# A pre-norm decoder layer: cross attention with folded weights, self attention by row groups

## What was changed

- Cross attention: `fold_qk` forms Wk_h Wq_h^T and `fold_vo` forms Wv_h Wo_h per head on the chip. The context is multiplied by them, so the normed tokens are the queries themselves, and the attention's result is already projected. `cross_queries` and `cross_project` are gone, and with them the padded copies of keys, values and transposed weights.
- Self attention: the masked copies of q (`qG`) are gone. Each head group is scored from its 32 rows, two units in turn (`score_pair`), and shift and exponential take both units in one instruction. In `attend` the transposed exponentials are the stationary operand, the values (18 columns, a column of ones per head among them) the moving one; the result is divided per token and head, and transposed (`transpose_o`).
- The first norm runs in quarters of the tokens; the value bias goes into the output row bias (`row_bias`).
- The router takes its two weights by tanh of half the logits' difference, not by exp.
- The order of every engine's list is new, written out call by call.

The diff, cut:

```diff
-MISC = (["ln1_0", "k_0", "q_0", "k_1", "q_1", "ln1_1", "v_0", "cv_0", "cv_1", "k_2", "q_2", "v_1",
...
+MISC = ["ln1_0", "row", "ln1_1", "k_0", "q_0", "k_1", "q_1", "kx_0", "v_0", "kx_1", "kx_2", "ln1_2", "pv_0",
+        "k_2", "ln1_3", "q_2", "k_3", "q_3", "pv_1", "v_1", "to_1", "kx_3", "to_0", "kx_4", "kx_5", "kx_6",
...
-        sbank = lambda u: bank[u % 3]
+        sbank = lambda u: bank[u % 4 if u < NU1 else (u - NU1) % 3]
...
             load_x(0)
-            load("xk", xwk_sb[0:DC, :], xw_k)
             load("aw", attn_raw, attn_w.rearrange("p k d -> p (k d)")[:, 0:5 * D])
+            load("xk", wk_raw, xw_k)
+            load("xq", wq_raw, xw_q)
             load_x(1)
...
...
+            def copy_kx(i):
+                h, hf = i % H2, i // H2
+                ps, free = misc_read(act, f"kx_{i}")
+                nc.scalar.copy(Kx[:, hf * BPH:(hf + 1) * BPH, h * S:(h + 1) * S],
+                               ps[:, :].rearrange("p (b t) -> p b t", t=S)).then_inc(free, 1)
+            def copy_vw(b):
+                ps, free = misc_read(act, f"vw_{b}")
+                nc.scalar.copy(VW[:, b, :], ps[:, :]).then_inc(free, 1)
+            def at_float16():
+                act.wait_ge(at_full, 1)
                 for j in range(2):
+                    nc.scalar.activation(at16[0:DC, 0, j], bank[4 + j][0:DC, :], ACT.Copy, scale=UP).then_inc(at_hi, 1)
...
+            def exponentials(u):
+                k, n = step(u), 2 if u < NU1 else 1
...
+                nc.scalar.activation(ex[:, u % NE:u % NE + n, :].rearrange("p n t -> p (n t)"),
+                                     sh[:, k % 2, 0:n * CH], ACT.Exp,
+                                     scale=SCALE1 if u < NU1 else SCALE2 / UP).then_inc(e_ready, 1)
...
+            def rest_at():
+                for j in range(2):
+                    dve.wait_ge(at_hi, j + 1)
+                    nc.vector.scalar_tensor_tensor(at16[0:DC, 1, j], bank[4 + j][0:DC, :], UP, at16[0:DC, 0, j],
+                                                   ALU.mult, ALU.subtract).then_inc(at_lo, 1)
...
+            def shift(u):
+                k, n = step(u), 2 if u < NU1 else 1
+                dve.wait_ge(s_full, u + n)
+                v = sc[:, u % 4:u % 4 + 2, :] if u < NU1 else sc[:, (u - NU1) % 3:(u - NU1) % 3 + 1, :]
...
+            def divide_o(quad):
+                ps, free = misc_read(dve, f"pv_{quad}")
+                v = ps[:, 0:2 * H1 * (D1 + 1)].rearrange("p (c e) -> p c e", e=D1 + 1)
+                link(nc.vector.reciprocal(rsum[:], v[:, :, D1]))
...
+                nc.vector.tensor_tensor(O_tok[:, quad % 2, :].rearrange("p (c d) -> p c d", d=D1), v[:, :, 0:D1],
+                                        rsum[:].unsqueeze(2).broadcast_to([P, 2 * H1, D1]), ALU.mult).then_inc(free, 1)
...
+            def fold_qk():
...
+                for hp in range(HP):
+                    for j in range(2):
+                        r = slice(j * S, (j + 1) * S)
+                        ins = mm(bank[4 + j][0:DC, hp * D:(hp + 1) * D], wk_raw[r, hp, :], wq_raw[r, hp, :],
+                                 start=True, stop=True)
...
             def context_keys(i):
+                h, hf = i % H2, i // H2
...
-                mm(ps[:, :], xwk_sb[:, hp * P:(hp + 1) * P], ctxT_sb[:, hf * HALF:(hf + 1) * HALF],
-                   start=True, stop=True).then_inc(full, 1)
+                mm3(ps[:, :], [at16[0:DC, s, h % 2, h // 2 * D:(h // 2 + 1) * D] for s in range(2)],
+                    [ctx16[0:DC, s, t] for s in range(2)]).then_inc(full, 1)
+            def context_values(b):
...
+                for c, w in ((0, 0), (1, 0), (0, 1)):
+                    for j in range(2):
+                        ins = mm(ps[j * S:(j + 1) * S, :], ctx16[0:DC, c, t], wvo16[0:DC, w, j],
+                                 start=(c == 0 and w == 0), stop=(w == 1), skip_group_check=True)
...
+            def score_pair(u):
+                quad, g = u // 4, u % 4
...
+                for pp in range(2):
+                    for b2 in range(2):
+                        b, t = 4 * quad + 2 * pp + b2, (2 * pp + b2) * S
+                        for i in range(2):
+                            grp = slice(32 * (g + i), 32 * (g + i + 1))
+                            ins = mm(sbank(u + i)[b2 * S:(b2 + 1) * S, pp * HG * S:(pp + 1) * HG * S],
+                                     qr[grp, quad % 2, t:t + S], kM[grp, b % BPH].rearrange("p i t -> p (i t)"),
+                                     start=True, stop=True)
...
             def attend(quad):
+                w = 2 * (D1 + 1)
+                for g in range(G):
+                    for pp in range(2):
+                        for a in range(2):
+                            for b2 in range(2):
+                                r = slice(b2 * S, (b2 + 1) * S)
+                                t, c = (2 * pp + a) * P + b2 * S, (8 * pp + 2 * g + a) * w
+                                ins = mm(ps[r, c:c + w], PT[:, (4 * quad + g) % NPT, t:t + S],
+                                         VM[:, 4 * quad + 2 * pp + b2, 2 * g + a, :], start=True, stop=True)
...
             def cross_attend(p):
...
+                for c in range(HP):
                     for b2 in range(2):
+                        t = c * P + b2 * S
+                        ins = mm(xpv[b2 * S:(b2 + 1) * S, 0:D], PT[:, u % NPT, t:t + S],
+                                 VW[:, 2 * p + b2, c * D:(c + 1) * D], start=(c == 0), stop=(c == HP - 1),
+                                 skip_group_check=True)
...
+            fold_qk()
+            transpose_xn(0)
+            fold_vo()
+            row_bias()
+            transpose_xn(1)
+            keys(0)
+            queries(0)
+            keys(1)
+            queries(1)
+            score_pair(0)
+            score_pair(2)
+            context_keys(0)
...
```

More of the change, by code:

```diff
@@ L233, in misc_read, with released, step, norm @@
             return bank[6 + b], misc_free[b]
+        def released(eng, *names):
+            last = {}
+            for name in names:
+                b, n = misc(name)
+                last[b] = max(n, last.get(b, -1))
+            for b, n in last.items():
+                eng.wait_ge(misc_free[b], n + 1)
+        def step(u):
+            return u // 2 if u < NU1 else NU1 // 2 + u - NU1
+        def norm(k):
+            if k < 4:
+                return 0, slice(2 * k, 2 * k + 2)
+            return k // 2 - 1, slice(k % 2 * TPH, (k % 2 + 1) * TPH)
         def routed_before(u):
@@ L361, in _ @@
             inverse_std(1)
[L362 to L369, removed]
@@ L370, in _ @@
-            mask_q(1)
-            mask_q(2)
+            inverse_std(2)
+            inverse_std(3)
+            rest_ctx()
+            split_chunk(0)
+            split_chunk(1)
+            split_chunk(2)
+            add_rows()
+            split_chunk(3)
+            split_chunk(4)
             mask_k(2)
-            for c in range(3):
-                split_chunk(c)
-            mask_q(3)
+            split_chunk(5)
+            split_chunk(6)
             mask_k(3)
-            for c in range(3, 8):
-                split_chunk(c)
@@ L379, in _ @@
-            inverse_std(2)
+            split_chunk(7)
+            x2_bias(0)
+            inverse_std(4)
             split_chunk(8)
[L381 to L394, removed]
+            split_chunk(9)
@@ L395, in _ @@
+            split_chunk(10)
+            split_chunk(11)
+            divide(16)
+            split_chunk(12)
+            inverse_std(5)
+            divide(17)
+            divide(18)
+            x2_bias(1)
+            divide(19)
+            divide(20)
+            divide(21)
+            divide(22)
+            inverse_std(6)
+            divide(23)
             for u in range(2 * KT - 2):
@@ new lines, in _ @@
+            exponentials(2)
+            copy_t(0)
+            copy_t(1)
+            copy_xnT(2)
+            copy_t(2)
+            copy_t(3)
+            copy_kx(2)
+            exponentials(4)
+            chunk_float16(3)
+            chunk_float16(4)
+            copy_t(4)
+            exponentials(6)
+            copy_xnT(3)
+            copy_t(5)
+            copy_t(6)
+            chunk_float16(5)
+            copy_t(7)
+            chunk_float16(6)
+            chunk_float16(7)
+            copy_v(1)
@@ new lines, in _ @@
+            exponentials(8)
+            copy_o(1)
+            copy_kx(3)
+            copy_o(0)
+            exponentials(10)
+            copy_kx(4)
+            copy_t(8)
+            copy_kx(5)
+            copy_kx(6)
+            copy_t(9)
+            copy_kx(7)
+            exponentials(12)
+            copy_vw(0)
+            copy_t(10)
+            copy_t(11)
+            copy_vw(1)
+            copy_vw(2)
+            copy_t(12)
+            exponentials(14)
+            chunk_float16(8)
@@ new lines, in _ @@
+            copy_t(13)
+            copy_t(14)
+            copy_xq(0)
+            copy_vw(3)
+            copy_t(15)
```

(272 more changed lines are left out.)

812 lines of the change are left out of this document (278 added, 534 removed), and 4 rows, old and new, of the table MISC.

## The program it belongs to

```python
# x [16,64,128], ctx [16,64,96]
x = x + self_attention(layernorm(x))    # 16 heads of 8, rotary embedding, biases on q, k, v and out
h = layernorm(x)                        # cross attention, 8 heads of 64
q, k, v = h @ Wq, ctx @ Wk, ctx @ Wv    # per head: softmax(q k^T / 8) v
x = x + concat(heads) @ Wo + bo
h = layernorm(x)                        # 2 shared experts + top 2 of 8 routed, hidden width 176
x = x + sum_shared(swiglu(h)) + sum_e(weight_e * swiglu_e(h))
```

## Baseline

| | |
|---|---|
| device time, median of 3 | 192.02 us (191.44 to 193.2) |
| the profiled execution | its span is 190.1 us; of its own time nothing but this span is listed |
| TensorE (PE) | 165.1 us busy, 87% |
| VectorE (DVE) | 134.7 us, 71% |
| ScalarE (ACT) | 115.7 us, 61% |
| GpSimd (POOL) | 81.8 us, 43% |
| chain that ended last | PE 53%, DVE 16%, ACT 14%, issue 7%, POOL 5%, DMA 3% |

### One profiled run, no edit

The page is one execution under the profiler, slowest core; times in us unless marked ns, Lnnn a source line. Parts: engine busy times, 40 slices in busy tenths (PEclk is TensorE's granted clock), DMA queues, the critical chain, the costliest instruction groups (busy, mean ns, idle before and its releaser), DMA issues.

```text
span 190.1 us, 4163 instructions
## 1 busy us (share of the span) xinstructions
PE 165.1 (87%) x1599; PEld 103.2 (54%) x1599; DVE 134.7 (71%) x279; ACT 115.7 (61%) x227; POOL 81.8 (43%) x78
## 2 busy tenths in 40 slices
PE   7576985999999689849999799997998799999992
PEld 2134543665657346635757687653664566666661
DVE  3468998969989627986184554888787987556642
ACT  2148178795788385658779974653649344555450
POOL 1459560847445000763052440074443455544540
PEclk9999999999999999996999999999999999999997
DMA  5980000031221200100000000000000001000001
GB/s 143 304 280 0 0 2 3 0 84 56 59 58 57 78 0 3 59 14 2 10 0 3 2 3 0 0 5 0 0 3 2 0 3 38 17 0 3 2 3 55
DMA packets 6900, 6.43 MB, mean 34 GB/s; under 512 B 736, under 2 KB 5312, under 8 KB 6880
## 3 DMA queue, kind: packets, MB, share of 16 engines
q1 hardware_dynamic: 6480, 5.63, 10.0%
q10 hardware_dynamic: 400, 0.53, 0.9%
HBM read 5.63 MB, written 0.52 MB: 32 GB/s over the span
## 4 chain that ended last, share of the span: by engine, by line
PE 53%; DVE 16%; ACT 14%; issue 7%; POOL 5%; DMA 3%; POOLq 1%; DVEq 0%; ACTq 0%
PE bank L930 6%; PE bank L1006 6%; PE bank L932 6%; PE bank L931 6%; DVE xn_sb L638 4%; PE bank L1175 4%; PE bank L1037 4%; PE bank L1100 4%; ACT Vx L487 3%; PE bank L1110 3%; DMA x_sb<-x_dram 3%; PE bank L1179 2%; POOL rstd L310 2%; PE bank L1159 2%; ACT ex L460 2%
## 5 line engine op out<-in xcount | busy, mean ns | idle before, releaser
L339 POOL TENSOR_TENSOR qG<-qG 128x512 f16<-128x512 f32 (+1 forms) x26 | 30.1, 1157 | 38.4 <-ACT qG L527 38.3
L520 ACT ACTIVATE qG<-bank 128x512 f32<-128x512 f32 (+1 forms) x28 | 16.7, 597 | 24.4 <-PE bank L932 24.4
L798 DVE TENSOR_TENSOR qG<-bank,qG 128x512 f32<-128x512 f32 (+1 forms) x28 | 19.3, 690 | 13.0 <-PE bank L932 11.5
L695 DVE TENSOR_REDUCE mx<-bank 128x8 f32<-128x512 f32 x24 | 16.3, 680 | 6.1 <-PE bank L1022 4.5
L527 ACT CAST qG<-qG 128x512 f16<-128x512 f32 (+1 forms) x28 | 17.1, 612 | 5.5 <-DVE qG L802 3.5
L460 ACT ACTIVATE ex<-sh 128x512 f32<-128x512 f32 x24 | 15.2, 632 | 6.6 <-DVE sh L698 6.5
L1006 PE MATMUL bank<-kM,qG 128*64 128x256 f32 x128 | 16.9, 390 | 1.3 <-DVE qG L679 1.3
L1175 PEld LDWEIGHTS bank<-wd_sb,qG 128*128 128x128 f16 (+1 forms) x224 | 14.7, 98 | 6.2 <-ACT qG L527 0.7
L698 DVE TENSOR_TENSOR sh<-bank,mx 128x512 f32<-128x512 f32 x24 | 16.6, 692 | 1.6 <-ACT ex L460 0.8
L1175 PE MATMUL bank<-wd_sb,qG 128*128 128x128 f16 (+1 forms) x224 | 17.1, 219 | 0.6 <-ACT qG L527 0.6
L802 DVE TENSOR_TENSOR qG<-bank,qG 128x512 f32<-128x512 f32 x22 | 15.2, 692 | 0.7
(11 more groups left out here) (131 smaller groups left out, 380.7 us busy)
## 6 DMA issues: line engine op xcount, KB each, us to landing
stage<-w_gate_dram SPq DMA_DIRECT2D x3, 256.0 KB, 6.6
stage<-w_up_dram SPq DMA_DIRECT2D x3, 256.0 KB, 2.6
stage<-w_down_dram SPq DMA_DIRECT2D x3, 256.0 KB, 2.9
x_sb<-x_dram SPq DMA_DIRECT2D x2, 256.0 KB, 5.7
out_dram<-x_sb SPq DMA_DIRECT2D x2, 256.0 KB, 2.3
ctxT_sb<-ctxT_dram ACTq DMA_DIRECT2D x1, 384.0 KB, 4.7
sel_sb<-selector_dram SPq DMA_DIRECT2D x1, 352.0 KB, 6.4
qG<-attn_w_dram SPq DMA_DIRECT2D x1, 320.0 KB, 5.9
```

The lines of the kernel that those rows point to most:

```text
L339: nc.gpsimd.tensor_tensor(hs[0:r, u % 2, 1, :], hh[0:r, u % 2, :], hs[0:r, u % 2, 0, :], ALU.subtract).then_inc(h_lo, 1)
L520: nc.scalar.activation(sg[0:r, u % 2, :], gbank(u)[0:r, :], ACT.Silu).then_inc(sg_ready, 1)
L695: link(nc.vector.reduce_max(mx[:, u % 2, :], v, AX.X))
L798: nc.vector.tensor_tensor(dst, ubank(u)[0:r, :], sg[0:r, u % 2, :], ALU.mult).then_inc(hu_ready, 1)
```

## Expected

TensorE was taken to bound the stretch from 23.6 to 123 us. From 192.0 us, 16.5 less there, 1 lost at the start and 1 won by tanh gave 175.5 us, between 165 and 184.

## On the chip

The kernel now needs 6.6% less time.

| | before | after |
|---|---|---|
| device time, median (range) | 192.11 us (191.44 to 193.2, 4 runs) | 181.37 us (179.15 to 182.44, 4 runs) |
| ratio to before | | 0.9345, 95% interval 0.9265 to 0.9425 |
| span of the profiled execution | 190.1 us | 180.6 us |
| TensorE / VectorE / ScalarE / GpSimd busy | 165.1 / 134.7 / 115.7 / 81.8 us | 157.8 / 130.9 / 98.4 / 71.4 us |

The kernel became faster by 10.7 us, 6.6% by the ratio. The profiled execution took 182.40 us; its granted clock was 0.927, and the ratio takes the two executions at 0.962 and 0.975 (180.33 and 179.15 us).

A forecast was written before the change was run, and what follows sets the result against it.

The forecast's parts named there:

- 16.5: Stretch before the expert part: net TensorE time the change was predicted to save, in us.
- TensorE bounds that stretch, with ScalarE's copies ending some of its waits: Between 23.6 and 123 us, before the expert part: TensorE, busy 88.0 of 99.4 us, sets the time.
- 12 had been estimated only as a side effect: ScalarE before the expert part: 12 us less from fewer copies, so that it should not replace TensorE as the bound.
- Row groups take 8 us off the self scores: Self attention scores, 16.2 us: two units' products run side by side in row groups, about 8 us go.
- The separate output projection goes (9.2 us): Cross attention: its output projection, 9.2 us, goes entirely, its weights being folded into the values.
- The context products cost 3 us more: Cross attention: 32 context products of three float16 passes replace 16 float32 ones and the query projections, 3 us more.
- Attention without its own denominators saves 2.5 us: Attention on TensorE: no separate denominator products, less four pairs of new transposes, gives about 2.5 us.
- The start loses 1 us: First 23.6 us: quarter norms, but also the weight products and their splitting, 1 us lost.
- tanh wins 1 us by a spared table load: Router: tanh instead of exp may spare a table load, 1 us won.
- The four terms of TensorE's sum: Before the expert part: self scores 8, output projection 9.2, attention 2.5, less 3 for context products; net 16.5 us less.
- The forecast of the other side: Row groups do not overlap, and fixed order with two shared banks leaves TensorE waiting: 194 us; slower given 0.05.

## Review

### Why the time fell by 10.7 us and not by 16.5

The measured outcome: 192.11 to 181.37 us, where 175.5 was forecast. The main cause of the gain is that work left TensorE and ScalarE together. In the kernel before, cutting about 17 us of copies from ScalarE alone gave 3.0% (186.95 us), cutting half to three quarters of several groups of products from TensorE alone (8 busy us, 15 by estimate at the full clock) gave nothing (192.45 us), and both cuts gave 5.3% (182.26 us), where the change gave 6.6%. Taking either engine's relief back out of the new kernel agrees: with 19.5 us of copies put back on ScalarE it took 194.27 us, no faster than before; with both units of a score pair on the same 32 rows, so that their products follow one another, it took 190.39 us at best. How the 10.7 us divide exactly between the parts of the change is not shown, since the parts work only together. What kept the time above the forecast shows in the profiled executions: 3.3 us given back where the expert part begins, and about 3 us of TensorE's lower clock. How the median's 5.9 us above the forecast divide is known no closer than that.

**"TensorE bounds that stretch, with ScalarE's copies ending some of its waits": this step did not hold.** It was read from averages of the kernel before between 23.6 and 123 us: TensorE busy 88.0 of 99.4 us, ScalarE 73. But the two hand each other small banks in turn, two of them for all projections, and TensorE waits for ScalarE's copies (ScalarE was 14% of the chain that ended last). The cuts show it: ScalarE's relief alone was worth 3.0%, TensorE's alone nothing (ratio 0.9994). Part of that nothing is the clock, 0.82 and 0.84 in the first two stretches of 20 us, from 1.00: about 15 us of products were cut and TensorE's busy time fell by 8.0, so by estimate up to 7 us of the missing gain could be the clock; how much of it is was not tried. The forecast could still come near, because the change took 17.3 us from ScalarE too, where 12 had been estimated only as a side effect.

**Row groups take 8 us off the self scores: right.** They took 16.9 us before and 8.4 after (7.7 with the clock kept up by blank products where TensorE had sat idle); a pair takes 1.09 us, and 1.99 when both units use the same rows.

**The separate output projection goes (9.2 us): right. The context products cost 3 us more: missed, they cost nothing more.** After, the 16 key products took 13.2 us and the 16 value products 12.6; before, keys, values and the cross queries took 10.4, 8.6 and 6.8, in sum the same 25.8. The products of the weights with each other came on top, 4.0 us (2.02 and 2.03, at the lower clock), but ahead of the first scores, where the forecast counted them with the start.

**Attention without its own denominators saves 2.5 us: missed, it cost 3.0 us more.** It took 4.4 + 4.2 us before, and 9.7 + 1.9 us with the new transposes after (8.1 + 1.7 with the clock kept up, still 1.2 us more). At the full clock the value products' 64 records per quad of sequences start 29 ns apart, though each moves only 18 columns; before, 64 records of 64 columns started 14 ns apart, on four column groups of the array where now two are used. On one column group that is a record every 58 ns now and every 56 ns before. The Trainium skill, TensorEngine Tiling, Performance Considerations, says that a product with one moving column takes as long as one with 60. The trace agrees in that the records of 18 columns were hardly shorter than those of 64 (211 and 219 ns). But no run here changed the width alone, and the weight loads, now of 64 columns for 32, were busy 7.9 of the 8.1 us, so they may set the 58 ns as well.

**The start loses 1 us, tanh wins 1 us by a spared table load: the first right, the second missed.** First scores came at 20.2 us, 1.1 us later (0.6 with the clock kept up). Two table loads of 1.28 us did go from the expert part. But exp had needed only the shifted logits (it ran at 119.21 us, ahead of the ranking), and tanh needs the ranking's result. Standing ahead of the first silu it kept ScalarE idle for 5.04 us, and the first hidden product fell 3.3 us behind. With tanh behind the first two silus the kernel took 177.91 us, and 1.5 us of the 3.3 came back in the trace.

**The clock was not in the sum.** The kernel before was at 2.4 GHz (1.00) for its first 80 us. The profiled execution of the kernel after ran at 1.2 GHz from 7.4 to 14.2 us, behind 3.2 us of idle TensorE, from 17.6 to 21.1, behind 1.9, and from 41.5 to 51.8, behind 2.0. With blank products put where TensorE had sat idle the granted clock was 1.00 there, and the stretch from the first scores (19.7 us) to the first expert product took 84.0 us, not 86.8: 16.7 us less than the 100.7 before, close to the 16.5 that had been summed. In that execution the whole adds up as 16.7 us won, 0.6 lost at the start and 3.3 at the handover, 12.8 us of span. Over all runs the filled kernel's 180.04 us does not separate from 181.37.

**That 16.5 came near is in part luck.** The four terms of TensorE's sum (8, 9.2, 2.5, less 3) add up to 16.7. With the clock kept up they measured 9.2 for the scores, 9.2 for the projection, 1.2 lost and not 2.5 won in the attention of the values, and 0.7 won (25.8 to 25.1 us) and not 3 lost in the context products: 17.9 us. Two terms missed by 3.7 us each, in opposite directions. The sum also took TensorE's busy time one for one as device time. That came near here, where ScalarE's work went with it; with TensorE's work cut alone it did not.

**The forecast of the other side** (row groups that do not overlap, 194 us) did not come about; with both units of a pair on the same rows, which cannot overlap, the kernel took 190.39 us at best, so its price was near.

In sum, in the profiled executions: 13.9 us won in the middle, 1.1 lost at the start, 3.3 lost at the handover, nothing in the rest.

### What to carry to other kernels

Where two engines pass small buffers to each other, a share of 54% or 73% busy is no slack: cut one engine's work on paper only together with the other's, and test the bound by a kernel with one engine's work taken out, with an eye on TensorE's clock in it. When a function is replaced by a cheaper one, look at what its input waits for, and at what stands behind it in its engine's list. Going from 64 moving columns to 18 bought nothing here, while twice as many array tiles side by side halved the scores (16.9 to 8.4 us), and half as many went with twice the time in the value products (4.4 to 8.1 us with the clock kept up).

### What the runs showed of the hardware

- Products on different 32-row groups ran side by side in both orders of issue: with four products (eight records) of one group issued ahead of four of the next, the pair still took 1.11 us, not the 1.99 of a pair on one group, and the record that signals the first unit's end was the 14th of 16 to start, not the 8th. The Trainium skill, TensorE: Matmul & The Clock Gate, Part 3, has products start and end in program order; this trace differs, and the measurement decides.
- Less work on TensorE lowered its clock: with cuts on TensorE alone the granted clock was 0.82 and 0.84 in the first two stretches of 20 us, where it had been 1.00. In the new kernel it fell behind idle time (3.2, 1.9 and 2.0 us), and did not fall there once that time was filled. Idle time did not lower it every time: in the kernel before it stayed at 1.00 behind 2.3 us of idle TensorE at 8.6 us, and fell behind 2.4 us at 82.2 us.
- A copy of 64 partitions took 0.58 us on ScalarE and one of 128 partitions the same (579 and 584 ns for 512 columns), so a copy cut into halves costs twice.
- Exp and tanh ran without a table load between them (tanh took 0.23 us behind the last exp). The Trainium skill, ScalarE: Activation LUTs, lists both in one set, and the trace agrees.
